# The last group's expert rows are summed by TensorE with diagonal matrices, and VectorE's closing work is put in another order

**Trace summary.** How to read it: one execution, slowest core, us unless ns; L and a number is a source line. 1 busy time by engine, 2 the same in 40 slices (tenths; PEclk the granted TensorE clock), 3 DMA queues, 4 the chain that set the end, 5 groups by cost and what they waited for, 6 DMA issues and landing times.

```text
span 397.8 us, 10378 instructions
## 1 busy us (share of the span) xinstructions
PE 328.3 (83%) x2675; PEld 252.7 (64%) x2676; DVE 298.3 (75%) x1293; ACT 218.1 (55%) x594; POOL 155.6 (39%) x187
## 2 busy tenths in 40 slices
PE   3893099996018859899999989999999999999962
PEld 3682096995005534455545559999999999996441
DVE  3785899999972887889887235777777777775897
ACT  2575457664002786877631136666666666652990
POOL 8300010000000026777777702666666666665000
PEclk9998565555558998999999998999999999999998
DMA  8800379969031002232348963555555545529994
GB/s 253 259 28 4 97 213 277 320 127 213 30 101 25 2 27 95 95 110 106 108 145 226 294 179 101 178 162 174 163 172 164 140 141 166 154 89 357 422 328 162
DMA packets 48803, 63.72 MB, mean 160 GB/s; under 512 B 10550, under 2 KB 40572, under 8 KB 47743
## 3 DMA queue, kind: packets, MB, share of 16 engines
q1 hardware_dynamic: 41679, 46.30, 40.0%
q0 software_dynamic: 6864, 16.86, 12.2%
q10 hardware_dynamic: 224, 0.12, 0.2%
HBM read 34.94 MB, written 30.28 MB: 164 GB/s over the span
## 4 chain that ended last, share of the span: by engine, by line
PE 48%; DVE 27%; ACT 9%; DMA 7%; issue 5%; POOL 2%; ACTq 1%; SPq 1%; DVEq 0%; POOLq 0%
PE psT L1265 9%; PE psC L1265 8%; PE psT L1275 8%; PE psT L1161 8%; PE psD L1255 4%; ACT back L951 3%; DVE V L1530 2%; DVE R L1455 2%; DMA back<-results 2%; PE psD L1023 2%; POOL slot_rows L701 2%; PE psD L1132 2%; DMA xk<-in_x 2%; DVE F L1453 2%; DVE mask L1524 2%
## 5 line engine op out<-in xcount | busy, mean ns | idle before, releaser
L701 POOL DMA_INDIRECT slot_rows<-stage,slot x64 | 62.2, 972 | 32.3 <-issue 16.5
L1161 PE MATMUL psT<-x2T,sw 128*128 128x512 f32 x128 | 57.7, 593 | 0.5 <-DVE silu L1561 0.5
L710 POOL DMA_INDIRECT results<-ys_near,idx x40 | 39.4, 986 | 37.0 <-issue 20.0
L1275 PE MATMUL psT<-w,hgT 128*128 x158 | 47.3, 382 | 0.6 <-DVE ys_far L1745 0.6
L710 POOL DMA_INDIRECT results<-ys_far,idx x39 | 38.5, 986 | 20.1 <-issue 15.1
L1265 PE MATMUL psT<-xsT,w_now 128*128 128x128 f32 x320 | 43.4, 280 | 0.0
L1265 PE MATMUL psC<-xsT,w_now 128*128 128x128 f32 x312 | 41.3, 276 | 0.0
L1265 PEld LDWEIGHTS psT<-xsT,w_now 128*128 128x128 f32 x320 | 40.0, 196 | 0.1
L1161 PEld LDWEIGHTS psT<-x2T,sw 128*128 128x128 f32 x128 | 23.3, 190 | 24.1 <-issue 23.0
L1265 PEld LDWEIGHTS psC<-xsT,w_now 128*128 128x128 f32 x312 | 38.2, 193 | 0.1
L930 ACT ACTIVATE w_now<-w 128x256 f32 x79 | 32.4, 411 | 6.1 <-issue 5.7
(11 more groups left out here) (291 smaller groups left out, 743.1 us busy)
## 6 DMA issues: line engine op xcount, KB each, us to landing
xs<-slot_rows SPq DMA_DIRECT2D x79, 129.0 KB
back<-results SPq DMA_DIRECT2D x8, 1024.0 KB, 12.9
slot_rows<-fill SPq DMA_DIRECT2D x32, 129.0 KB, 4.6
xk<-in_x SPq DMA_DIRECT2D x4, 1024.0 KB, 10.2
out<-xk SPq DMA_DIRECT2D x7, 512.0 KB, 6.5
w<-in_L_ffn_We SPq DMA_DIRECT2D x1, 2048.0 KB, 12.5
b<-in_L_ffn_be SPq DMA_DIRECT2D x1, 2048.0 KB, 12.2
slot_rows<-stage,slot POOLq DMA_INDIRECT x64
```

What stands on the lines that cost most here:

```text
L701: pool.indirect_dma_start(out=slot_rows, out_offset=bass.IndirectOffsetOnAxis(ap=slot[:, w, T:T + 1], axis=0), in_=stage[:, T, :], in_offs ...
L710: pool.indirect_dma_start(out=results, out_offset=bass.IndirectOffsetOnAxis(ap=idx[:, u:u + 1], axis=0), in_=ys(u), in_offset=None, bounds ...
L1161: mm = pe.matmul(psT[m][w][:, :, :].rearrange("p a b -> p (a b)"), (sw1, sw3)[w][:, c, m * P:(m + 1) * P], x2T[:, g, c, :], start=(c == 0) ...
L1275: pe.matmul(psY[c % 2], hgT[:, (c - 2) % 4, :], w2f[:, bass.ds(e, D)], start=True, stop=True).then_inc(y_done, 1)
```

**Timings so far.**

- median of three runs: 397.72 us
- profiled execution: its own time, its span: 399.5 us, 397.8 us
- TensorE, matmuls: 328.3 us busy (83% of the span)
- VectorE: 298.3 us (75%)
- ScalarE: 218.1 us (55%)
- GpSimd: 155.6 us (39%)
- mean granted TensorE clock: 0.884 of full speed

**Computes.**

```python
weights, idx = _gate(xf, gate_w, gate_b)          # two experts of 16 for each token
combine = (one_hot(idx, E) * weights[..., None]).sum(1)
h1 = einsum('td,edi->tei', xf, We1) + be1
h3 = einsum('td,edi->tei', xf, We3) + be3
yo = einsum('tei,eid->ted', silu(h1) * h3, We2) + be2
y = einsum('te,ted->td', combine, yo)
z = silu(xf @ ws1 + bs1) * (xf @ ws3 + bs3) @ ws2 + bs2   # shared expert
return x + (y + z)                                # xf is the layernorm of x
```

**Change tried.** GpSimd builds eight diagonal matrices (`diag`, in the place of a part of `x2T` that has been read by then), the weights of the last four tiles for both experts, from the identity matrix, between its scatters and its sends. TensorE multiplies them with `back[7]` and accumulates into the banks of the shared expert's last group, so that VectorE's last `shared_add` takes up both; `scale_rows(7)` on ScalarE and `combine(7)` on VectorE go. On VectorE, `combine(0)` comes before `shared_add(5)` instead of behind it, the parts of the shared expert move one place later or earlier among the combinations, and both halves of `shared_add(6)` come before `combine(5)`.

```diff
--- before.py
+++ after.py
@@ -226,7 +226,9 @@
     stage = place("stage", [P, TILES, ROW], at=cursor)
     prev_at = cursor[0]
     prevb = place("prevb", [P, TILES // GT + 1, E], BF16, at=cursor)
+    x2T_at = cursor[0]
     x2T = place("x2T", [P, TOK // 512, KC, 512], at=cursor)
+    diag = place("diag", [P, 2, 4, P], at=[x2T_at + 4 * size([P, KC, 512], F32)])
     silu_at = cursor[0]
     silu = place("silu", [P, 2, MS, 512], at=cursor)
     assert cursor[0] <= front_end, (cursor[0], front_end)
@@ -322,6 +324,7 @@
     cst_ready = sem("cst_ready")
     mask_padded = sem("mask_padded")
     pads_zeroed = sem("pads_zeroed")
+    diag_ready = sem("diag_ready")
     const_ready = sem("const_ready")
     pool_step = sem("pool_step")
     dve_step = sem("dve_step")
@@ -702,6 +705,13 @@
                         out=slot_rows, out_offset=bass.IndirectOffsetOnAxis(ap=slot[:, w, T:T + 1], axis=0),
                         in_=stage[:, T, :], in_offset=None).then_inc(scattered[T % GT // (GT - LAG)], 16)
 
+            pool.wait_ge(etab_ready, 1)
+            for w in range(2):
+                for u in range(4):
+                    ins = pool.tensor_scalar(diag[:, w, u, :], ident[:, :], wt[:, w, TILES - 4 + u:TILES - 3 + u], None,
+                                             ALU.mult)
+            ins.then_inc(diag_ready, 1)
+
             def send(i, u):
                 pool.wait_ge(y_read, 8 * i + u + 1)
                 if not isinstance(i, int) or 8 * i + u + 4 <= SLOT_TILES:
@@ -964,7 +974,6 @@
             shared_silu_half(7, 1)
             scale_rows(5, 1)
             scale_rows(6, 1)
-            scale_rows(7, 0, 1)
 
         @block.tensor
         def _(pe):
@@ -1181,7 +1190,14 @@
                 pe.matmul(z, onesb[0:3 * QUAD, :], bs2_rows[0:3 * QUAD, :], start=True, stop=False)
                 for m in range(MS):
                     mm = pe.matmul(z, silu[:, silu_half(g), m, (2 * j + u) * P:(2 * j + u + 1) * P], sw2[:, m, :],
-                                   start=False, stop=(m == MS - 1))
+                                   start=False, stop=(g < 7 and m == MS - 1))
+                if g == 7:
+                    if j == u == 0:
+                        pe.wait_ge(diag_ready, 1)
+                        pe.wait_ge(tail_in[7], 16)
+                    for w in range(2):
+                        mm = pe.matmul(z, diag[:, w, 2 * j + u, :], back[7][:, 2 * j + u, w, :],
+                                       start=False, stop=(w == 1))
                 if u:
                     mm.then_inc(z_ready, 1)
 
@@ -1769,8 +1785,8 @@
             dve.wait_ge(biases_loaded, 16)
             dve.wait_ge(expert_weights_loaded, 112)
             pipeline(dve, dve_step_of)
-            whole = (1, 2, 3, 4, 7)
-            parts_of = (0, 2, 4, 6, 8, 9, 10, 12)
+            whole = (1, 2, 3, 4)
+            parts_of = (0, 2, 4, 6, 8, 9, 10)
 
             def combine(g, w):
                 rows = xk[:, 4 * g:4 * g + 4, 0:D]
@@ -1783,7 +1799,7 @@
                         ins = dve.scalar_tensor_tensor(out=xk[:, T, 0:D], in0=back[g][:, T % 4, w, :],
                                                        scalar=wt[:, w, T:T + 1], in1=xk[:, T, 0:D],
                                                        op0=ALU.mult, op1=ALU.add)
-                if w and g < 7:
+                if w:
                     ins.then_inc(combined, 1)
                 else:
                     link(ins)
@@ -1795,31 +1811,29 @@
                 return dve.tensor_tensor(pair, z_bank(g, j).rearrange("p (t d) -> p t d", t=2), pair,
                                          ALU.add).then_inc(z_used, 1)
 
-            shared_add(5)
-            dve.wait_ge(z_used, 12)
+            dve.wait_ge(z_used, 10)
             combine(0, 0)
             combine(0, 1)
-            shared_act_half(6, 0)
+            shared_add(5)
             combine(1, 0)
             combine(1, 1)
-            shared_act_half(6, 1)
+            shared_act_half(6, 0)
             combine(2, 0)
             combine(2, 1)
-            shared_act_half(7, 0)
+            shared_act_half(6, 1)
             combine(3, 0)
             combine(3, 1)
+            shared_act_half(7, 0)
+            combine(4, 0)
             shared_act_half(7, 1)
-            combine(4, 0)
+            shared_add_half(6, 0)
             combine(4, 1)
-            shared_add_half(6, 0)
+            shared_add_half(6, 1)
+            dve.wait_ge(z_used, 14)
             combine(5, 0)
             combine(5, 1)
-            shared_add_half(6, 1)
-            dve.wait_ge(z_used, 14)
             combine(6, 0)
             combine(6, 1)
-            combine(7, 0)
-            combine(7, 1)
             shared_add(7)
```

**Forecast.** The prediction took VectorE to set the tail's end, with ScalarE setting the pace up to the last silu product. It summed 397.7 - 2.4 - 1.2 + 0.8 = 394.9 us, range 393.7 to 396.7.

**Outcome.** Change in run time: -0.64%.

The changed kernel is a little faster: 395.43 us median against 398.17 us (20 runs of each), a ratio of 0.9936 with a 95% interval of 0.9915 to 0.9957, so about 2.5 us (1.7 to 3.4). The profiled execution took 394.51 us, its span is 392.5 us.

What follows compares the result with a forecast made beforehand.

Steps and rivals of the forecast that it cites:

- The additions taken off VectorE: Tail after the expert loop: both additions of group 7 leave VectorE, about 2.4 us, all on the path.
- The first combination moved ahead: First group's combination starts near 362.6 while VectorE waits; half of group 4's combination, 1.2 us, then fits before the last silu product.
- TensorE's added 3.6 us: Eight more 128x256 f32 products for four tiles on TensorE, about 3.6 us, ending near 390.1, before VectorE asks.
- GpSimd's eight products: Eight small products on GpSimd fall between its scatters and its sends, and should be hidden.
- ScalarE's eight fewer scalings: ScalarE loses eight scalings at its end, claimed to be off the path.
- The stores: Group 6's 512 KB and the last two of 256 KB come within 1.4 us, not 3.8, giving back 0.8 us.
- The strongest way to a slower end: Earlier stores and GpSimd's work delay landings and sends; TensorE's last bank some 8 us late, VectorE waits, about 399 us.

**Why the prediction was right.**

The main cause of the gain is VectorE's shorter work at the end. The last two additions of expert rows left it for TensorE (2.4 us), and its first combination moved into time in which it had waited (1.2 us). Counted from ScalarE's first scaling, which the change leaves alone, VectorE ended 29.08 us later before and 25.37 us later after, 3.71 us less; this stretch is called the tail here. The stores behind its end gave 0.8 us back, so that the end comes 2.9 us sooner; the timed runs show 2.5 us (0.9936, interval 0.9915 to 0.9957).

- **The additions taken off VectorE, forecast at 2.4 us.** Right, in the new order: with the new order alone the tail was 27.88 us, with the products as well 25.37 us, 2.5 us less. In the old order the forecast would have been too much: with the products alone the tail was 27.34 us, 29.08 - 27.34 = 1.7 us less than before, since VectorE then waited 0.69 us for TensorE.
- **The first combination moved ahead, forecast at 1.2 us.** Right as it stands: the new order alone, with the additions still on VectorE, took 1.20 us off the tail (29.08 to 27.88 us). The forecast moved 3.4 us of work into an idle stretch and counted 1.2 us for it, because ScalarE sets the pace up to its last silu; the changed kernel's VectorE indeed waits 1.01 us for that silu. The 1.20 us was measured for all moves of the new order together; what each one is worth was not tried.
- **What the prediction left out of this step:** the order also lets VectorE free group 6's two PSUM banks sooner. The forecast counted on TensorE beginning group 7 at 382.8 us, though in the kernel before VectorE freed that bank only at about 384.9 us, and did not say that this needs the new order. TensorE now begins the last group 380.18 - 363.40 = 16.8 us into the tail without a pause; with the products alone it began at 385.20 - 366.11 = 19.1 us, behind a wait of 2.17 us. The two parts of the change together gained 3.7 us, each by itself 1.2 and 1.7 us: they are worth 0.8 us more together than apart.
- **TensorE's added 3.6 us, forecast as hidden.** Right, but by little: it was 3.4 us, TensorE ended at 387.71, and VectorE took up its last bank at 388.09. With each product made twice the tail grew by 3.1 of 3.4 us. The forecast's reason was another, and that its end agrees is luck: it had TensorE held up until group 7's rows land (382.8 us, 17.0 us into the tail) and done at 390.1, 24.3 us into the tail; TensorE was done 387.71 - 363.40 = 24.3 us into the tail, but no wait for the rows is in the trace. They land near 360.2 + 20.0 = 380.2 us, and the products that need them begin at 381.16, right behind the shared expert's. TensorE's own work, which has no pause in the tail, set its end.
- **GpSimd's eight products, forecast as hidden.** Right: 4.67 us from 229.26, and GpSimd then sat idle for 7.98 us until there was something to send. ScalarE's eight fewer scalings, forecast as off the path, were off it: in the kernel before they were done at 387.39 us, and VectorE added group 7's rows only from about 391 us on.
- **The stores, forecast to give back 0.8 us.** Right in its cause: 2.9 us became 3.7 us, and without the store of group 6 they took 2.8 us with the rest unchanged. The forecast gave no working for its 0.8 us, so that the size agrees is luck. The last two stores land 3.2 us after their issue when 512 KB are still on their way, 2.3 us when not. The Trainium skill, "DMA: Bandwidth & Descriptors", section "Anatomy of one DMA", puts one transfer at about 2.0 us and its bytes over 436 GB/s, by which 256 KB would take an estimated 2.6 us; it gives this for transfers issued by GpSimd, and for these stores issued by SyncE the measured 2.3 us stand.
- **The 5.3 us between the two traces** would have made the forecast look too cautious. 2.4 us of it is the place where the tail starts. In the six traces it starts at 365.8 to 366.3 us where TensorE's granted clock averaged 0.79 over 234 to 242 us, and at 362.7 to 364.0 us where it was 1.00. The changed kernel's instructions up to there are on both sides of that split (363.40, and 366.29 in the kernel without the last full store), so it is not decided by the change; whether the change makes one form more frequent is not shown.

The strongest way to a slower end, TensorE's last bank coming some 8 us late, did not come about; it takes more work on TensorE or a later bank: with each product made twice VectorE waited 3.02 us, and with the products in the old order 0.69 us.

**What to carry to other kernels.**

Work taken off the engine that ends last is worth its full time only while the engine that takes it over still ends first: here the products needed the earlier release of a bank to be worth 2.5 us, and without it were worth 1.7 us. An end that comes sooner also pushes the last stores together, so the sum needs a term for stores that are still on their way when the last ones are issued (here 0.8 us). When one trace of each kernel differs by more than the timed runs do, cut the traces at the last event that the change can't touch, and compare only what lies behind it.

**What the runs showed of the hardware.**

At the start of the expert loop TensorE's granted clock sometimes fell to half, 1.2 GHz, for some microseconds (0.50 over 238 to 240 us in three of six traces). Before it, TensorE waited for the first rows from the DMA. The first wait, in TensorE's timeline of the kernel before:

```profile
235.39 0.99 PE L1255 MATMUL psD<-ident,xs 128*128 128x128 f32 x4 [1.24 <-DMA xs<-slot_rows]
```

and of the kernel after:

```profile
234.75 0.94 PE L1271 MATMUL psD<-ident,xs 128*128 128x128 f32 x4 [0.94 <-DMA xs<-slot_rows]
```

In the three traces with the fall this wait was 1.17, 1.24 and 1.81 us, in the three without it 0.69, 0.94 and 1.04 us; the granted clock of 238 to 240 us was 0.50 in the former and 1.00 in the latter. The tail started 2.7 us later in the mean of the former (366.08 against 363.36 us). Of these 2.7 us 1.0 us was there already when TensorE's first product of the loop began (235.57 against 234.54 us in the mean), and 1.7 us came behind it; a granted clock of 0.79 over 8 us is 1.7 us of the full clock lost, about as much as that part. Six traces show that the longer wait and the fall go together, not that the one causes the other, nor why one execution waits longer than another. The Trainium skill, "TensorE: Matmul & The Clock Gate", section "HAM oscillation — how this bites in real kernels", describes waits for the DMA that put the clock back to its lower level; these rows agree in kind, but the waits that it describes are longer than the 1.17 to 1.81 us here, and the measured rows stand. A kernel with some filling work for TensorE in that wait was not tried.
